# Five split units instead of four in each cross layer of a recommendation tower, with two operands copied to PSUM and loads reordered

### What is the reference?

```python
def _cin_forward(x, Ws, bs):
    x0 = x
    h = x
    xs = []
    for i in range(n_layers):
        B, F, E = x0.shape
        G = h.shape[1]
        z = (x0[:, :, None, :] * h[:, None, :, :]).reshape(B, F * G, E)
        y = jax.nn.relu(jnp.einsum('oc,bce->boe', Ws[i], z) + bs[i][None, :, None])
        if i != n_layers - 1:
            half = y.shape[1] // 2
            x_keep, h = (y[:, :half, :], y[:, half:, :])
        else:
            x_keep, h = (y, y)
        xs.append(x_keep)
    return jnp.sum(jnp.concatenate(xs, axis=1), axis=2)
...
z = _L0_rec_ref(e, W0, b0, W1, b1, W2, b2)
h = jnp.concatenate([z.reshape(z.shape[0], -1), dense_ctx], axis=1)
h = jnp.maximum(h @ W_top1 + b_top1, 0.0)
h = jnp.maximum(h @ W_top2 + b_top2, 0.0)
y = h @ W_top3
```

### Which lines change?

It does five things. The kinds of the eight units go from `PPSSPSDP` to `PPDSSDSP`: three plain units instead of four, two D units instead of one, at the third and sixth place, with a ring of six split buffers instead of five. From the second chunk on, VectorE's products for layer 0 and for the rest read one operand from PSUM, where ScalarE has copied it (`copy_bases`) into the two buffers that hold layer 1's h and are free at that time. ScalarE's `evacuate` is cut in two, and layer 0's comes after the last rounding of layer 2, no longer after the second. The last layer's weights are loaded after the second chunk's `rot`, no longer after the first chunk's `xrep`. The dense inputs are loaded and split at the start. In the last chunk's layer 2 a D unit is handled as S, before and after.

```diff
@@ -33,7 +33,7 @@
-KINDS = "PPSSPSDP"
+KINDS = "PPDSSDSP"
 SPLIT_UNITS = [k for k in range(UNITS) if KINDS[k] != "P"]
 PLAIN_UNITS = [k for k in range(UNITS) if KINDS[k] == "P"]
 SPLITS = len(SPLIT_UNITS)
@@ -42,7 +42,7 @@
 PLAIN_RING = 4
 WHOLE_RING = 3
 PSUM_RING = 1
-SPLIT_RING = 5
+SPLIT_RING = 6
 LAG = 2
 LOW_LAG = 3
 XREP_PARTS = 2
@@ -178,6 +178,11 @@
         y = [ps("y0", COLS), ps("y1", COLS)]
         h = [[ps(f"h{layer}{turn}", COLS) for turn in "ab"] for layer in range(2)]
         z_psum = ps("z_psum", PSUM_RING * UNIT * COLS)[:].rearrange("p (r u n) -> p r u n", r=PSUM_RING, u=UNIT)
+        rest_base = h[1][0][0:FIELDS, :]
+        pair_base = h[1][1][:]
         mlp = [z_psum[:, t // UNIT, t % UNIT, :] for t in range(PSUM_RING * UNIT)] + [h[0][t][:] for t in range(TURNS)]
         def rows_of(tile, row, count, n):
@@ -223,6 +228,7 @@
         h_ready = [[sem(f"h{layer}{turn}_ready") for turn in "ab"] for layer in range(2)]
         kept_ready = [sem("kept0_ready"), sem("kept1_ready"), sem("kept2_ready")]
         h1_copied = sem("h1_copied")
+        base_ready = sem("base_ready")
         kept01_summed = sem("kept01_summed")
         kept2_summed = sem("kept2_summed")
         dense_cleared = sem("dense_cleared")
@@ -252,6 +258,11 @@
             sp.dma_start(bias_sb[:], biases).then_inc(bias_loaded, 16)
             sp.dma_start(w_whole[1], w1[:, PLAINS:UNITS]).then_inc(w_loaded[1], 16)
             sp.dma_start(w_plain[1][:], w1[:, 0:PLAINS]).then_inc(w_loaded[1], 16)
+            sp.wait_ge(dense_cleared, 2)
+            for g in range(3):
+                rows = slice(FIELDS * g, FIELDS * g + EMB)
+                sp.dma_start(dense_sb[rows, :], dense).then_inc(dense_loaded, 16)
+                sp.dma_start(top1d_sb[rows, :], top1[2 * P:2 * P + EMB, :]).then_inc(dense_loaded, 16)
             def store_x0(c):
                 u = c % 2
@@ -264,7 +275,6 @@
                 sp.wait_ge(x0_stored[c % 2], 32 * (c // 2 + 1))
                 if c:
                     sp.wait_ge(rest_made, c)
-                    sp.wait_ge(plain_made, plain_no[0, c - 1, UNITS0 - 1] + 1)
                 at = x0_dram[c]
                 n = cols[c]
@@ -273,6 +283,8 @@
                                    ap=[[n * step, count] for step, count in dims] + [[1, n]])
                 sp.dma_start(rest_rot[:, :, 0:n], window(0, (1, FIELDS), (FIELDS // 2, 2))).then_inc(rest_loaded, 16)
+                if c:
+                    sp.wait_ge(plain_made, plain_no[0, c - 1, UNITS0 - 1] + 1)
                 sp.dma_start(rows_of(rot[:], 0, 1, n), window(0, (1, FIELDS), (0, QUARTER))).then_inc(rot_loaded[0], 16)
                 for k in range(UNITS0):
                     sp.dma_start(rows_of(rot[:], 1 + UNIT * k, UNIT, n),
@@ -299,16 +311,10 @@
             for c in range(chunks):
                 store_x0(c)
                 load_rot(c)
-                load_xrep(c)
-                if c == 0:
+                if c == 1:
                     sp.dma_start(w_whole[2], w2[:, PLAINS:UNITS]).then_inc(w_loaded[2], 16)
                     sp.dma_start(w_plain[2][:], w2[:, 0:PLAINS]).then_inc(w_loaded[2], 16)
-                if c == 1:
-                    sp.wait_ge(dense_cleared, 2)
-                    for g in range(3):
-                        rows = slice(FIELDS * g, FIELDS * g + EMB)
-                        sp.dma_start(dense_sb[rows, :], dense).then_inc(dense_loaded, 16)
-                        sp.dma_start(top1d_sb[rows, :], top1[2 * P:2 * P + EMB, :]).then_inc(dense_loaded, 16)
+                load_xrep(c)
             sp.dma_start(top1_bias_sb[:], top1_bias).then_inc(top_loaded, 16)
             sp.dma_start(top2_bias_sb[:], top2_bias).then_inc(top_loaded, 16)
             sp.dma_start(top3_sb[:], top3).then_inc(top_loaded, 16)
@@ -391,8 +397,11 @@
                     dve.wait_ge(rest_low, c)
                     dve.wait_ge(rest_high, 3 * c)
                 n = cols[c]
+                if c:
+                    dve.wait_ge(base_ready, 2 * c)
                 nc.vector.tensor_tensor(out=rest_whole[:, 0:n], in0=rest_rot[:, 1, 0:n],
-                                        in1=rest_rot[:, 0, 0:n], op=ALU.mult).then_inc(rest_made, 1)
+                                        in1=rest_base[:, 0:n] if c else rest_rot[:, 0, 0:n],
+                                        op=ALU.mult).then_inc(rest_made, 1)
             def make_layer0(c):
                 n = cols[c]
@@ -404,7 +413,8 @@
                     nc.vector.tensor_tensor(
                         out=z_plain[:, no % PLAIN_RING, :, 0:n],
                         in0=rows_of(rot[:], 1 + UNIT * k, UNIT, n).rearrange("p (t n) -> p t n", t=UNIT),
-                        in1=rows_of(rot[:], 0, 1, n).unsqueeze(1).to_broadcast([P, UNIT, n]),
+                        in1=(pair_base[:, 0:n] if c else rows_of(rot[:], 0, 1, n)
+                             ).unsqueeze(1).to_broadcast([P, UNIT, n]),
                         op=ALU.mult).then_inc(plain_made, 1)
             def multiply(layer, c, k, to):
@@ -505,6 +515,7 @@
                                     in1=w_rest_parts[2 * FIELDS:REST, :].bitcast(F32),
                                     op=ALU.subtract).then_inc(w_low_ready, 1)
             make_w_low(1)
+            make_dense_low()
             make_rest(0)
             make_layer0(0)
             for c in range(chunks):
@@ -520,8 +531,6 @@
                 if c + 1 == chunks:
                     make_sums_low(first_sample[c])
                 make_layer(2, c)
-                if c == 3:
-                    make_dense_low()
             sum_kept01(chunks - 1)
             sum_kept2(chunks - 1)
             dve.wait_ge(score_acc, 1)
@@ -702,17 +711,35 @@
                     round_high(rest_parts[FIELDS * part:FIELDS * (part + 1), 0:cols[c]],
                                rest_whole[:, 0:cols[c]]).then_inc(rest_high, 1)
-            def evacuate(layer, c):
+            def copy_bases(c):
+                n = cols[c]
+                if c >= 2:
+                    act.wait_ge(plain_made, plains_to[2, c - 2])
+                    act.wait_ge(split_made, splits_to[2, c - 2])
+                act.wait_ge(rest_loaded, 16 * (c + 1))
+                nc.scalar.activation(rest_base[:, 0:n], rest_rot[:, 0, 0:n], ACT.Copy).then_inc(base_ready, 1)
+                act.wait_ge(rot_loaded[0], 32 * (c + 1))
+                nc.scalar.activation(pair_base[:, 0:n], rows_of(rot[:], 0, 1, n), ACT.Copy).then_inc(base_ready, 1)
+            def evacuate_h(layer, c):
                 n = cols[c]
                 acc = y_of(layer, c)
                 if layer == 0:
                     act.wait_ge(rest_used, c + 1)
                 else:
                     act.wait_ge(split_used, splits_to[1, c])
+                    if c + 1 < chunks:
+                        act.wait_ge(rest_made, c + 2)
                 up = slice(HALF, P)
                 bias = bias_sb[up, layer:layer + 1]
                 for at in (0, HALF):
                     relu(h[layer][0][at:at + HALF, 0:n], acc[up, 0:n], bias).then_inc(h_ready[layer][0], 1)
+            def evacuate_kept(layer, c):
+                n = cols[c]
+                acc = y_of(layer, c)
+                up = slice(HALF, P)
+                bias = bias_sb[up, layer:layer + 1]
                 if layer == 0:
                     if c >= 2:
@@ -730,6 +757,8 @@
                     flat = kept01[:, c % 2, 0:n]
                 else:
                     act.wait_ge(h1_copied, c + 1)
+                    if c + 1 < chunks:
+                        act.wait_ge(plain_made, plain_no[0, c + 1, UNITS0 - 1] + 1)
                     flat = h1_flat[:, 0:n]
                 for g in range(QUARTER):
                     at = HALF + SPREAD * ((g + 1) % TURNS)
@@ -761,31 +790,37 @@
             act.wait_ge(w0_loaded, 16 * 5)
             round_high(w_rest_parts[:], w_rest[:]).then_inc(w_high_ready, 1)
             make_w_high(1)
+            make_dense_high()
             act.wait_ge(bias_loaded, 16)
             make_rest_high(0, (0, 1, 2))
-            evacuate(0, 0)
+            evacuate_h(0, 0)
+            evacuate_kept(0, 0)
             for c in range(chunks):
                 turn_h(0, c)
+                if 0 < c < chunks - 1:
+                    copy_bases(c + 1)
                 for j, k in enumerate(SPLIT_UNITS):
                     make_high(1, c, k)
                     if j == 1 and c:
                         evacuate2(c - 1)
                     if j == 2 and c + 1 == chunks:
                         make_top1_high()
-                if c == 2:
-                    make_dense_high()
                 if c == 0:
                     make_w_high(2)
+                if c == 0:
+                    copy_bases(1)
                 if c + 1 < chunks:
                     make_rest_high(c + 1, (0, 1, 2))
                 else:
                     make_sums_high(c)
-                evacuate(1, c)
+                evacuate_h(1, c)
```

(6 more changed lines are left out.)

### What did one profiled run look like?

One profiled execution on the slowest core, in us unless ns is written; L12 is line 12 of the kernel. 1 busy time (PEld: TensorE's weight loads), 2 busy tenths in 40 slices (PEclk: granted clock), 3 DMA queues, 4 the chain that ended last, 5 costly groups with the idle time before them and its releaser, 6 DMA issues.

```text
span 510.0 us, 5048 instructions
## 1 busy us (share of the span) xinstructions
PE 493.0 (97%) x1601; PEld 295.4 (58%) x1601; DVE 445.6 (87%) x407; ACT 334.1 (66%) x481; POOL 397.5 (78%) x255
## 2 busy tenths in 40 slices
PE   5688899999999999999999999999999999999998
PEld 2377655655556665656565665656565665656762
DVE  2379899999999999999999999999999999989720
ACT  2365859485775859496675859495775859586622
POOL 6478889978898888879798888889798887747350
PEclk9989999999999999999999999999999999999998
DMA  4766683918265472909174552809183552902000
GB/s 140 220 167 166 136 221 89 251 22 230 53 170 121 134 157 61 228 13 253 31 192 99 143 148 88 204 18 243 34 219 72 159 130 69 221 0 84 0 0 0
DMA packets 25499, 63.56 MB, mean 125 GB/s; under 512 B 7105, under 2 KB 12641, under 8 KB 21634
## 3 DMA queue, kind: packets, MB, share of 16 engines
q1 hardware_dynamic: 21378, 62.20, 46.9%
q0 software_dynamic: 4096, 1.06, 2.2%
HBM read 61.66 MB, written 1.57 MB: 124 GB/s over the span
## 4 chain that ended last, share of the span: by engine, by line
PE 85%; DVE 5%; DMA 3%; issue 3%; SPq 2%; ACT 1%; POOL 1%; DVEq 0%; ACTq 0%
PE y L584 40%; PE y L561 11%; PE y L574 11%; PE y L563 11%; PE y L546 9%; DMA x_rows<-gathered 2%; DVE z_plain L413 1%; DVE z_whole L413 1%; PE h1a L661 1%; DVE rest_whole L394 1%; SPq L297 1%; PE h1b L661 1%; DMA rot<-x_rows 1%; PE y L552 1%; POOL gathered L329 1%
## 5 line engine op out<-in xcount | busy, mean ns | idle before, releaser
L347 POOL TENSOR_TENSOR z_low<-z_whole,z_high 128x1024 fp32r<-128x1024 f32 (+1 forms) x103 | 230.3, 2268 | 35.1 <-ACT z_high L676 34.8
L584 PE MATMUL y<-z_plain,w_plain 128*128 128x512 f32 (+1 forms) x544 | 237.4, 569 | 0.9 <-DVE z_plain L413 0.8
L584 PEld LDWEIGHTS y<-z_plain,w_plain 128*128 128x128 f32 x544 | 102.5, 190 | 85.9 <-issue 77.6
L329 POOL DMA_INDIRECT gathered<-table,idx x128 | 122.4, 956 | 34.4 <-issue 32.8
L676 ACT ACTIVATE z_high<-z_whole 128x1024 fp32r<-128x1024 f32 (+1 forms) x103 | 101.8, 1004 | 53.2 <-DVE z_whole L413 51.7
L561 PE MATMUL y<-z_high,w_high 128*128 128x512 f32 (+1 forms) x272 | 126.4, 467 | 3.0 <-ACT z_high L676 3.0
L563 PE MATMUL y<-z_high,w_low 128*128 128x512 f32 (+1 forms) x272 | 102.9, 381 | 0.0
L574 PE MATMUL y<-z_low,w_high 128*128 128x512 f32 (+1 forms) x272 | 88.5, 427 | 0.9 <-POOL z_low L347 0.9
L676 ACT ACTIVATE rest_parts<-rest_whole 32x512 fp32r<-32x512 f32 (+1 forms) x51 | 30.8, 604 | 71.7 <-DVE rest_whole L394 70.9
L561 PEld LDWEIGHTS y<-z_high,w_high 128*128 128x128 f32 x272 | 51.7, 190 | 29.9 <-ACT z_high L676 15.1
L574 PEld LDWEIGHTS y<-z_low,w_high 128*128 128x128 f32 x272 | 49.8, 188 | 24.3 <-issue 13.9
(11 more groups left out here) (82 smaller groups left out, 467.6 us busy)
## 6 DMA issues: line engine op xcount, KB each, us to landing
xrep<-x_rows SPq DMA_DIRECT2D x120, 256.0 KB, 9.2
rot<-x_rows SPq DMA_DIRECT2D x30, 512.0 KB, 6.1
rot<-x_rows SPq DMA_DIRECT2D x19, 256.0 KB, 3.1
gathered<-table,idx POOLq DMA_INDIRECT x128, 4.1
xrep<-x_rows SPq DMA_DIRECT2D x16, 128.0 KB, 3.8
rest_rot<-x_rows SPq DMA_DIRECT2D x15, 128.0 KB, 2.1
w_staging<-w SPq DMA_DIRECT2D x2, 512.0 KB, 5.3
w_plain<-w SPq DMA_DIRECT2D x2, 512.0 KB, 6.7
```

Of the source, the lines that this page charges most:

```text
L329: nc.gpsimd.indirect_dma_start(out=gathered[:, u, q * EMB:(q + 1) * EMB], out_offset=None, in_=table, in_offset=bass.IndirectOffsetOnAxis( ...
L347: nc.gpsimd.tensor_tensor(out=z_low[:, no % SPLIT_RING, :, 0:n], in0=z_whole[:, whole_no[layer, c, k] % WHOLE_RING, :, 0:n], in1=z_high[:, ...
L584: last = nc.tensor.matmul(y_of(layer, c)[:, 0:cols[c]], w_plain[layer][:, j, t, :], z_plain[:, no % PLAIN_RING, t, 0:cols[c]], start=k + t ...
```

### What were the times without the change?

| | |
|---|---|
| median of 3 runs | 510.69 us (509.65 to 511.34) |
| profiled execution's own time, and its span | 512.79 us, 510.0 us |
| TensorE matmul (PE) busy | 493.0 us, 97% |
| VectorE (DVE) busy | 445.6 us, 87% |
| ScalarE (ACT) busy | 334.1 us, 66% |
| GpSimd (POOL) busy | 397.5 us, 78% |
| granted TensorE clock, mean | 0.993 |
| chain that ended last | PE 85%, DVE 5%, DMA 3%, issue 3% |

### Did it help?

The edit cost 3.5% of the run time.

The kernel after takes 528.38 us (median of 4 runs, 527.22 to 531.67) against 511.01 us before on the same chip (4 runs, 509.65 to 511.95): 1.0353 times the time before, 95% interval 1.0299 to 1.0406. The profiled execution took 527.22 us, with a span of 525.4 us against 510.0.

What follows compares the result with a forecast made beforehand. The prediction took TensorE to bound the steady state. From 511.01 us before, it counted +11 us for layer 2, -5 for layer 1 and about +1 for the start, and forecast 516 us, range 507 to 521.

Steps and rivals of the forecast that it cites:

- +11 us for layer 2: Layer 2 in the steady chunks: TensorE's stall before the sixth unit makes it some 0.8 us longer, 14 times.
- -5 for layer 1: Layer 1 in the steady chunks: VectorE leads by over 3 us, so the cross saves 0.34 us, 15 times.
- +1 for the start: First chunks: the later last-layer weights and the copies behind them may cost about 1 us.
- TensorE bounds the steady chunk, and a split unit is cheaper there: Both crosses run back to back on TensorE; a plain unit made split saves 0.34 us per cross if operands come in time.
- The sixth unit comes too late in layer 2: TensorE wants the sixth unit at 257.4, it is ready near 258.6: a stall of about 1.2 us per chunk.
- the rival, 501 us: VectorE's freed time reaches layer 2, the sixth unit comes in time, both crosses save 0.34 us; chance of faster 0.17.
- VectorE's freed time: VectorE per chunk: most of a 3.39 us multiplication goes, two subtractions of 1.23 us come; layer 2 can't use it.
- The dense loads: At the start: loading the dense inputs there falls into time when ScalarE waits, with no cost given.

### Why was the prediction right in direction and wrong in size?

The forecast was 516 us, 5 us more than before, with a range up to 521; it became 528.38, 17.4 us more. The main cause lies in the first three chunks, where two new waits of ScalarE cost 10.0 us: with both undone the kernel took 517.62 us. The prediction's terms, +11 us for layer 2, -5 for layer 1 and +1 for the start, add up to 7 us, near 518; it gives no reason for the 2 us between that and its forecast.

**TensorE bounds the steady chunk, and a split unit is cheaper there: right.** A cross (one layer's products for one chunk) with five split units in place of four was to fall from 12.4 to 12.06 us; layer 1's, "cross 1", fell to 12.02.

**The sixth unit comes too late in layer 2: right, and nearly in size.** TensorE was expected to stall about 1.2 us in layer 2 (it stood 0.93 us), because its high products of four units now stand in a row while VectorE, which starts that layer only when ScalarE has written h1a, makes five units and a subtraction before the sixth. Cross 2 was to take some 0.8 us more; it takes 13.12 us against 12.4, 0.7 more. With TensorE's low products issued one unit earlier, and no engine's work changed, cross 2 fell by the 0.46 us of two passes, and the kernel from 17.4 to 11.9 us above before; a chunk then took 28.36 us, less than the 28.48 before. So the order of TensorE's products held back part of the gain that the rival, 501 us, counted on. As the change stands a chunk became 0.33 us longer (28.81); from the fourth chunk's layer 0 to the last one's this added 3.5 us, since two of the chunks before took 28.8 us too. VectorE's rest product did shrink, from 3.39 to 0.67 us, but two more subtractions of 1.2 us took most of that, and VectorE's idle time ahead of layer 2, where it waits for ScalarE's h1a, grew from 0.50 to 1.52 us. This is why VectorE's freed time, on which the rival rested, didn't reach layer 2.

**The start: wrong by a factor of ten, and this is the main cause of the result.** The step that failed is "The later last-layer weights and the copies behind them may cost the start about 1 us; the dense loads go into time when ScalarE waits". TensorE's layer 0 of the fourth chunk came at 89.05 us and not at 76.32, 12.7 us later, of 15.4 us by which the profiled execution grew. Two waits of ScalarE, which takes its work in order, make up most of it:

- The last layer's weights are now issued after the second chunk's `rot`, at 28.15 us and not at 18.88, and land 8.5 us after that. ScalarE waits 6.92 us to round them, and the second chunk's copies, which the prediction saw, stand behind. VectorE's rest product waits 8.86 us for the copies and TensorE's layer 0 of that chunk starts at 40.26 us, not 32.42. With these loads put back alone, the kernel stood 11.2 us above before, not 17.4.
- From the second chunk on, ScalarE's copies to PSUM stand ahead of layer 1's roundings and ask for the next chunk's `rot` (its replicated rows), a layer before VectorE needs it. In the first chunks it isn't there: ScalarE waits 4.38 us, and TensorE 5.35 us for roundings that need nothing of it. With one chunk's copies moved behind the roundings the wait came back in the next chunk, 7.83 us on TensorE (529.2 us); with all of them moved it went, and the kernel stood 13.0 us above before.

With both undone together the kernel took 517.62 us, 7.4 us above before: 10.0 of the 17.4 us, known to some 3 us, were these two waits. The prediction names no row of the start for its 1 us; its rows are of a chunk in the middle, and that the copies ask for `rot` ahead of the roundings it doesn't mention. In the middle they do cost no wait for a load: from 110 to 460 us the waits view of the kernel after shows ScalarE waiting for VectorE and TensorE alone.

**The dense loads: missed, but of no account alone.** They were taken to cost nothing, since ScalarE idles at that time. ScalarE's time was not what they cost: the first gathers' rows landed 5.17 us after the fourth gather's issue, not 2.67. The rows of the kernel before and of the kernel after (start of the issue, us to landing):

```profile
7.33 2.67 DMA gathered<-table,idx
```

```profile
7.20 5.17 DMA gathered<-table,idx
```

With the loads and their splitting put back the fourth chunk's layer 0 came 3.2 us earlier, but the splitting in the busy middle took 2.3 us of it, and the time stayed (528.25 us).

**What stays open.** TensorE's granted clock was 0.78 on average from 20 to 40 us and 0.76 from 40 to 60 us (1.00 is 2.4 GHz, the lower level 1.2 GHz), where it had been 0.91 and 1.00. It went with the waits: 1.00 from 25 to 32 us, 0.50 from 40 to 43 us, right after TensorE's wait of 7.75 us, 1.00 again from 46 to 53 us, 0.51 from 58 to 62 us, right after the wait of 5.35 us, and 1.00 from 62 us on. Eight plain passes of 256 columns took 3.78 us at 40.26 and 1.89 at 50.64; sixteen split passes took 3.58 us from 57.88 and 2.10 from 46.00. An estimate from these rows is that some 3 us of the slow start are matmuls run at the lower level behind these two waits. No run separates this share from the waits: with both undone the clock of the span rose from 0.981 to 0.990 along with them. That the dense loads delay the gathers' rows by keeping the DMA engines busy (94% of their time from 8 to 10 us, 34% with the loads put back) is argued from the traces; another cause was not tried. Both waits undone and the low products one unit earlier were not run together.

### What carries over to other kernels?

When an operation is moved ahead on an engine that works in order, ask what it waits for at the first few rounds, not only in the middle: everything queued behind it inherits the wait, though it needs nothing of the data. When a unit of work becomes cheaper on the bounding engine, redo the order of arrivals unit by unit in each stage, since a run of cheap units asks for the last one earlier than the supplier, bound by another wait, can make it. Busy time freed on an engine helps only if the stage that follows doesn't start with a wait for something else.

### What did the runs show of the hardware?

A VectorE multiplication of 32x512 took 3.39 us with both operands in SBUF while GpSimd was subtracting, and 0.67 us with one of them in PSUM, GpSimd subtracting there too. Where GpSimd did not subtract, in the second chunk, the 32x256 one took 0.41 us both ways. GpSimd's own subtraction of the rest, which overlapped VectorE's layer 0 in both kernels, fell from 2.66 to 1.27 us on average, although nothing of it was changed; VectorE's layer 0 had by then also one operand in PSUM. The groups of the kernel before and then of the kernel after, 250 to 360 us (columns: line, engine, operation, out<-in, shapes, count, busy us, mean ns, idle before):

```profile
L394 DVE TENSOR_TENSOR rest_whole<-rest_rot 32x512 f32<-32x512 f32 x4 | 13.6, 3393 | 0.0
...
L337 POOL TENSOR_TENSOR rest_parts<-rest_whole,rest_parts 32x512 fp32r<-32x512 f32 x3 | 8.0, 2661 | 3.9 <-ACT rest_parts L676 3.9
```

```profile
L402 DVE TENSOR_TENSOR rest_whole<-rest_rot,h1a 32x512 f32<-32x512 f32 x4 | 2.7, 666 | 0.0
...
L343 POOL TENSOR_TENSOR rest_parts<-rest_whole,rest_parts 32x512 fp32r<-32x512 f32 x4 | 5.1, 1272 | 0.0
```

The Trainium skill, "SBUF — State Buffer", section "Who interferes with whom", says that a VectorE instruction with two SBUF inputs contends with a GpSimd instruction that reads SBUF, and that one with at most one SBUF input, outside the 2-port modes, doesn't. The rows agree, for VectorE (3.39 against 0.67 us) and for GpSimd (2.66 against 1.27 us).
